# Value products of an attention kernel in two groups of sixteen key tiles, with eighteen places for probabilities

### What does this kernel compute?

```python
th = conv1x1(feature_map, w_theta)      # B, 64, 4096
ph = conv1x1(feature_map, w_phi)
g  = conv1x1(feature_map, w_g)
score  = softmax(einsum('bcn,bcm->bnm', th, ph), axis=-1)      # 4096 x 4096
lat    = einsum('bnm,bcm->bnc', score, g).reshape(B, L, H, W)
sa_out = gamma_sa * conv1x1(lat, w_o) + feature_map
enc    = conv1x1(sa_out, w_theta)
score2 = softmax(einsum('bcn,bcm->bnm', enc, concepts.T), axis=-1)   # 4096 x 256
lat2   = einsum('bnm,bcm->bnc', score2, concepts.T).reshape(B, L, H, W)
out    = gamma_moca * conv1x1(lat2, w_o) + sa_out
```

### What does the change do?

`AV`, the number of key tiles in a group of value products, goes from 8 to 16, so that the groups stand at tiles 15 and 31. VectorE makes its additions at the same places of its program (`t % AV == AV - 1`), and so they move from tiles 7, 15, 23 and 31 to 15 and 31. `NE`, the places for probabilities, goes from 16 to 18, and a function gives the place of a tile: tiles 2 to 15 and 18 to 31 share places 0 to 13; tiles 0, 1, 16 and 17 have a place each. ScalarE's waits before it writes a place follow that. TensorE waits once before a group for its last probabilities, where it waited before each tile.

```diff
-NE = 16
-AV = 8
+NE = 18
+AV = 16
+def slot(t):
+    return t + 14 if t < 2 else t - 2 if t < 16 else t if t < 18 else t - 18
...
             def exp_scores(b, j, t):
-                n = (b * BLOCKS + j) * KEYTILES + t
-                started = not (isinstance(n, int) and n < NE)
+                kb = b * BLOCKS + j
+                n = kb * KEYTILES + t
                 act.wait_ge(scores_ready, n + 1)
-                if started:
-                    kb, u = (b * BLOCKS + j, t - NE) if t >= NE else (b * BLOCKS + j - 1, t - NE + KEYTILES)
+                ago, u = (1, t) if slot(t) >= 14 else (1, t + 16) if t < 16 else (0, t - 16)
+                if ago == 0 or not (isinstance(kb, int) and kb == 0):
                     if u in DVE_TILES:
-                        act.wait_ge(probs_added, kb * DVE_SUMS + DVE_TILES.index(u) + 1)
+                        act.wait_ge(probs_added, (kb - ago) * DVE_SUMS + DVE_TILES.index(u) + 1)
                     else:
-                        act.wait_ge(pool_added, kb * len(POOL_TILES) + POOL_TILES.index(u) + 1)
-                    act.wait_ge(probs_used, n - NE + 1)
-                nc.scalar.activation(probs[:, t % NE, :], score_bank[t % NS][:, :], ACT.Exp).then_inc(probs_ready, 1)
+                        act.wait_ge(pool_added, (kb - ago) * len(POOL_TILES) + POOL_TILES.index(u) + 1)
+                    act.wait_ge(probs_used, (kb - ago) * KEYTILES + u + 1)
+                nc.scalar.activation(probs[:, slot(t), :], score_bank[t % NS][:, :], ACT.Exp).then_inc(probs_ready, 1)
...
                     if t % AV == AV - 1:
                         if t == AV - 1:
                             pe.wait_ge(sums_folded, kb + FIRST)
+                        pe.wait_ge(probs_ready, kb * KEYTILES + t + 1)
                         for u in range(t - AV + 1, t + 1):
-                            pe.wait_ge(probs_ready, kb * KEYTILES + u + 1)
                             half = slice(64 * (u % 2), 64 * (u % 2) + 64)
-                            mm(sum_bank[half, :], values[:, u, :], probs[:, u % NE, :], start=u < 2,
+                            mm(sum_bank[half, :], values[:, u, :], probs[:, slot(u), :], start=u < 2,
                                stop=u >= KEYTILES - 2).then_inc(probs_used, 1)
```

More of the change, by code:

```diff
@@ L495, in add_share @@
                         pool.wait_ge(probs_added, kb * DVE_SUMS)
-                    nc.gpsimd.tensor_tensor(pool_total[:, :], probs[:, 0, :], probs[:, 1, :], ALU.add)\
+                    nc.gpsimd.tensor_tensor(pool_total[:, :], probs[:, slot(0), :], probs[:, slot(1), :], ALU.add)\
                         .then_inc(pool_added, 2)
@@ L499, in add_share @@
                 pool.wait_ge(pool_added, kb * len(POOL_TILES) + POOL_TILES.index(t))
-                nc.gpsimd.tensor_tensor(pool_total[:, :], pool_total[:, :], probs[:, t % NE, :], ALU.add)\
+                nc.gpsimd.tensor_tensor(pool_total[:, :], pool_total[:, :], probs[:, slot(t), :], ALU.add)\
                     .then_inc(pool_added, 1)
@@ L793, in add_share @@
                         dve.wait_ge(probs_added, kb * DVE_SUMS)
-                    nc.vector.tensor_tensor(dve_total[:, :], probs[:, DVE_TILES[0] % NE, :],
-                                            probs[:, DVE_TILES[1] % NE, :], ALU.add).then_inc(probs_added, 2)
+                    nc.vector.tensor_tensor(dve_total[:, :], probs[:, slot(DVE_TILES[0]), :],
+                                            probs[:, slot(DVE_TILES[1]), :], ALU.add).then_inc(probs_added, 2)
                     return
                 dve.wait_ge(probs_added, kb * DVE_SUMS + DVE_TILES.index(t))
-                nc.vector.tensor_tensor(dve_total[:, :], dve_total[:, :], probs[:, t % NE, :], ALU.add)\
+                nc.vector.tensor_tensor(dve_total[:, :], dve_total[:, :], probs[:, slot(t), :], ALU.add)\
                     .then_inc(probs_added, 1)
```

### What did one profiled run look like?

One profiled execution on the slowest core, in us unless ns is written; L12 is line 12 of the kernel. 1 busy time (PEld: TensorE's weight loads), 2 busy tenths in 40 slices (PEclk: granted clock), 3 DMA queues, 4 the chain that ended last, 5 costly groups with the idle time before them and its releaser, 6 DMA issues.

```text
span 3541.7 us, 57777 instructions
## 1 busy us (share of the span) xinstructions
PE 3324.4 (94%) x14568; PEld 2023.3 (57%) x14568; DVE 2548.4 (72%) x3752; ACT 1746.9 (49%) x3017; POOL 2387.2 (67%) x1732
## 2 busy tenths in 40 slices
PE   6999899998999989999999989999999999999974
PEld 5555555556555565554655556555555556555532
DVE  6788477765788568885788847887578866788643
ACT  4455455555455554554555545555445555455531
POOL 2788657773777837777477765777557784777832
PEclk9999999999999999999999999999999999999976
DMA  4000211004222242222322223222332223222288
GB/s 143 11 14 10 70 53 25 23 11 129 54 80 81 67 145 77 81 74 75 120 75 80 78 92 96 81 80 78 113 99 79 80 74 99 70 81 81 66 259 264
DMA packets 252709, 298.04 MB, mean 84 GB/s; under 512 B 116496, under 2 KB 117008, under 8 KB 252432
## 3 DMA queue, kind: packets, MB, share of 16 engines
q1 hardware_dynamic: 252432, 294.94, 28.0%
HBM read 185.71 MB, written 84.00 MB: 76 GB/s over the span
## 4 chain that ended last, share of the span: by engine, by line
PE 85%; DVE 5%; issue 5%; DMA 2%; POOL 2%; ACT 1%; DVEq 0%; SPq 0%; ACTq 0%; POOLq 0%
PE sum_bank L1129 25%; PE score_bank L1001 13%; PE score_bank L1003 13%; PE max_bank L936 12%; PE score_bank L966 4%; PE side_bank L966 3%; PE side_bank L1055 3%; DVE tile_max L748 2%; PE side_bank L954 1%; PE side_bank L1070 1%; PE side_bank L1072 1%; POOL pool_total L500 1%; PE max_bank L929 1%; PE side_bank L1018 1%; PE side_bank L1050 1%
## 5 line engine op out<-in xcount | busy, mean ns | idle before, releaser
L500 POOL TENSOR_TENSOR pool_total<-pool_total,probs 128x512 f32<-128x512 f32 x1408 | 1907.4, 1355 | 351.4 <-ACT probs L613 231.4
L748 DVE TENSOR_REDUCE tile_max<-max_bank 128x1 f32<-128x512 f32 (+1 forms) x1920 | 1296.9, 688 | 471.1 <-PE max_bank L936 426.7
L613 ACT ACTIVATE probs<-score_bank 128x512 f32<-128x512 f32 x2048 | 1155.0, 598 | 766.8 <-PE score_bank L1003 710.8
L1129 PE MATMUL sum_bank<-probs,values 128*64 128x512 f32 x4096 | 935.4, 598 | 0.0
L1001 PE MATMUL score_bank<-queries,keys_high 128*128 (+1 forms) x2048 | 844.3, 412 | 21.7 <-ACT probs L613 12.0
L1003 PE MATMUL score_bank<-queries_shift,keys_low 128*128 128x512 f32 x2048 | 816.0, 398 | 0.0
L936 PE MATMUL max_bank<-keys_high,search_q 128*128 128x512 f32 x1792 | 779.4, 435 | 20.2 <-DVE tile_max L748 15.0
L1129 PEld LDWEIGHTS sum_bank<-probs,values 128*64 128x64 f32 x4096 | 271.4, 136 | 531.6 <-issue 468.7
L936 PEld LDWEIGHTS max_bank<-keys_high,search_q 128*128 128x128 f32 x1792 | 338.8, 189 | 282.7 <-issue 139.4
L1001 PEld LDWEIGHTS score_bank<-queries,keys_high 128*128 128x128 f32 x2048 | 391.1, 191 | 182.1 <-issue 67.9
L798 DVE TENSOR_TENSOR dve_total<-dve_total,probs 128x512 f32<-128x512 f32 x384 | 430.4, 1121 | 61.4 <-ACT probs L613 52.9
(11 more groups left out here) (162 smaller groups left out, 3087.8 us busy)
## 6 DMA issues: line engine op xcount, KB each, us to landing
x_in<-in_x SPq DMA_DIRECT2D x64, 1024.0 KB, 5.3
resid<-in_x SPq DMA_DIRECT2D x56, 1024.0 KB, 5.4
out<-resid SPq DMA_DIRECT2D x56, 1024.0 KB, 4.2
search_q<-queries SPq DMA_DIRECT2D x64, 256.0 KB, 4.4
lat_in<-lat_scratch SPq DMA_DIRECT2D x120, 128.0 KB, 3.0
mix_in<-lat_scratch SPq DMA_DIRECT2D x112, 128.0 KB, 3.2
mix_in<-clat_scratch SPq DMA_DIRECT2D x112, 128.0 KB, 3.2
queries_shift<-queries SPq DMA_DIRECT2D x64, 128.0 KB, 4.3
```

The costliest lines, as they stand in the source:

```text
L500: nc.gpsimd.tensor_tensor(pool_total[:, :], pool_total[:, :], probs[:, t % NE, :], ALU.add)\
L613: nc.scalar.activation(probs[:, t % NE, :], score_bank[t % NS][:, :], ACT.Exp).then_inc(probs_ready, 1)
L748: nc.vector.reduce_max(out, searched[:, :], AX.X).then_inc(max_taken, 1)
L1129: mm(sum_bank[half, :], values[:, u, :], probs[:, u % NE, :], start=u < 2, stop=u >= KEYTILES - 2).then_inc(probs_used, 1)
```

### How fast was the old version?

| what | value |
|---|---|
| time, median of 3 runs (lowest to highest) | 3540.78 us (3540.41 to 3543.1) |
| the profiled execution's own time, and its span | 3543.5 us, 3541.7 us |
| busy: TensorE, VectorE, GpSimd, ScalarE | 94%, 72%, 67%, 49% |
| mean granted clock of TensorE | 0.972 |
| chain that ended last: TensorE, of it the value products (L1129) | 85%, 25% |
| value products (L1129): instructions, busy time | 4096, 935.4 us |
| searches (L936): instructions, busy time, idle before | 1792, 779.4 us, 20.2 us |
| maxima (L748, VectorE): instructions, mean of one | 1920, 688 ns |
| first score product (L1001), idle before | 21.7 us |

### What did the forecast say?

The prediction took TensorE to bound the attention blocks, with no idle time in the stretch read. Its terms summed as 3541 - 32 + 54 + 8 = 3571 us; it predicted 3569 us, range 3535 to 3592.

### Did it help?

The kernel now needs 1.4% more time.

The kernel after takes 3591.23 us (median of 4 runs, 3582.61 to 3594.39), the kernel before 3540.6 us (3540.22 to 3543.1): ratio 1.0138, 95% interval 1.0119 to 1.0156, about 50 us slower. The profiled execution of after took 3582.61 us (span 3580.8), the quickest of its four. The mean granted clock was 0.975 in it and 0.973 to 0.974 in the other three, 0.972 in the profiled one of before. So the pair of traces shows 39 us of the difference; at equal clocks it is 44 us (after 3582.61 at 0.975, before 3536.8 to 3540.3) to 50 us (3592.3 and 3594.4 at 0.973, before 3543.0 to 3544.6).

A forecast was written before the change was run, and what follows sets the result against it.

The forecast's parts named there:

- The gain: Attention blocks on TensorE: two value-product groups fewer in each of 64 blocks, 0.25 us each, 128 x 0.25 = 32 us gained.
- The wait before the encoding: Tile 8: without tile 7's group, TensorE waits 1.1 us for VectorE's normalised result in 49 blocks, 54 us lost.
- The first block of each batch: 25 maxima in the first sixteen tiles outlast TensorE's searches and scores; 1 us on each of eight, 8 us lost.
- the places of probabilities: Probability places stay free: reuse is still sixteen tiles or more behind; no cost put in the sum.
- The other side: VectorE, without additions, ends its chain before the encoding; no wait, only 32 us gained, 3509 us; chance of faster 0.17.

### Why was the prediction right in direction and wait, and short by 22 us?

The prediction was 3569 us (its sum gave 3571), range 3535 to 3592; measured were 3591 us, just inside: two of the four executions, 3592.34 and 3594.39 us, lie beyond the range. That the range held is in part luck, since a term of some 20 us was missing.

**The main cause.** The value products of tiles 0 to 7 and 16 to 23 had covered slower work of other engines, and without them TensorE, which sets the pace of these blocks, waits. In the two traces its idle time rises by 75 us, while its busy time falls by 36 us (by 26.5 against the same kernel with groups of eight, profiled at the same mean clock). 51.6 us of the waiting stand before the concept encoding (49 times 1.05 us, for VectorE's normalisation), 18.9 us before the first score of a next block (for the shift row's way through memory), 5.2 us before searches. With groups of eight in the same kernel it took 3541 us, as before the change; with only the group at tile 7 taken away 3581, with only the one at tile 23 taken away 3618.

**The gain, predicted 32 us: about right.** The term was 0.25 us for each of 128 groups saved. From one group of a block to the same of the next, the kernel before took 44.59 us:

```profile
1807.81 3.65 PE L1129 MATMUL sum_bank<-probs,values 128*64 128x512 f32 x16
...
1852.40 3.65 PE L1129 MATMUL sum_bank<-probs,values 128*64 128x512 f32 x16
```

and the kernel after 45.17 us (timelines, TensorE):

```profile
1814.69 7.09 PE L1137 MATMUL sum_bank<-probs,values 128*64 128x512 f32 x32
...
1859.86 7.09 PE L1137 MATMUL sum_bank<-probs,values 128*64 128x512 f32 x32
```

That is 0.58 us more with a wait of 1.15 us in it, so 0.57 us less work, 0.29 us for each of two groups, or 36 us if all 64 blocks were like this one. Over the whole kernel it is less: with groups of eight put back and the same mean clock TensorE was busy for 3315.0 us, against 3288.5, which is 26.5 us. Nor is the gain even: with only the group at tile 7 gone such a block took 0.17 us less work, with only that at tile 23 gone 0.13. The Trainium skill says under "TensorEngine Tiling (Array Packing)", Key Properties, that changing the tiling mode drains TensorE. The trace agrees that something is paid at each change between 128x128 and 128x64 products, 0.10 us going in and 0.11 us going out, and it is small: a tenth of a microsecond each. Whether it is a drain the trace doesn't tell.

**The wait before the encoding, predicted 1.1 us in 49 blocks, 54 us: right,** 49 waits of mostly 1.15 us, 51.6 us. Laying VectorE's chain, as measured, against TensorE's, as measured, with the group taken out, gave the wait to a tenth. The reason that went with it, that the encoding needs the normalised result, was wrong: the encoding reads the batch before. It waits because it writes the side bank out of which the row sum is read, and its wait is for the product behind the row sum. In the trace of the kernel after the row sum of one block ends at 1829.13 and the product at 1829.90, so a wait for the row sum alone would let the encoding start about 0.8 us sooner; that wasn't tried. What the comparison didn't give is what the wait is worth. With the encoding two tiles later these waits were gone and the time fell only from 3591 to 3577 us, since the searches then waited 48.9 us for maxima instead of 20.2, and TensorE's idle time in all fell by 16 us. As the traces read, the cause is that VectorE spends 1.46 us on the normalisation, while only two banks hold searches that wait for it, and that nothing of TensorE's long enough stands there. With each maximum 0.13 us shorter as well (a quarter of the columns left out) the time was 3545 us; what that edit brings to the kernel before wasn't measured.

**The first block of each batch, predicted 8 us: wrong in place.** I put it on the dense searches of the first block, 25 maxima in its first sixteen tiles. The waits for maxima there stay at 2.1 us in each of batches 1 to 7, in both traces. The 5.2 us that are new are all in batch 0, about 0.9 us in six blocks after the first: it has no encoding to wait at, and the search behind the normalisation waits instead. That 8 us stood in the sum for something that cost 5.2 elsewhere was luck.

**The step that was missing: the shift row.** I asked of the group at tile 7 what it had covered, and not of the one at tile 23. For the places of probabilities I checked the distances; for the row that must be back from memory within eight tiles I didn't. In batch 0, where no side work stretches the block, TensorE waits 17.7 us for it in seven blocks. Behind the three longest waits (3.3 to 3.7 us) the clock falls from 2.4 to 1.2 GHz; over the batch 10.2 us were lost to it against 6.8 before (the granted clock summed over windows of 10 us). With the 5.2 us before searches, and some 4 us of switches saved, that is the 22.5 us that batch 0 lost (375.1 to 397.6 us). With the row sent four tiles earlier batch 0 took 374.7 us (3.4 us of it lost to the clock), though the whole kernel fell only from 3591 to 3582 us. So the sum had nothing where 18.9 us of waits and 3.4 us of clock stood. That this is just the size of the miss is partly chance: the other terms were each off by 2 to 6 us, and the profiled execution was 9 us quicker than the median.

The Trainium skill puts the fixed cost of a transfer that GpSimd issues at about 2 us (DMA: Bandwidth & Descriptors, Anatomy of one DMA); the two here are issued by SyncE. Twice that, an estimate, would be 4 us for the round trip and would have fitted into the 5.6 us of eight tiles at 0.70 us each. The trace differs: 1.4 to 3.2 us from the issue of the store to that of the load, and 4.3 to 5.1 us on to the score product, 5.7 to 8.3 us in the seven blocks of batch 0; the trace of this kernel decides.

**The clock and the profiled pair.** The traces differ by 39 us and the medians by 50 us, since the profiled execution of after had the highest mean clock of its four (0.975) and that of before the lowest seen of that kernel (0.972). A thousandth of it goes with 2 to 4 us in these runs. Against the kernel after with groups of eight put back, which was profiled at 0.975 too, the difference is 43 us (3539.85 and 3582.61).

**The other side.** The other outcome that the prediction named was 3509 us, the gain alone: VectorE, rid of its addition at tile 7, would be done in time. It was rid of it, and the row sum started at 1828.45, right behind a maximum begun at 1827.84, but from there the chain takes 1.45 us, and TensorE had no more than two tiles of work beside the maximum and the chain.

### What carries over to other kernels?

When a long piece of work of the bounding engine is moved, list every exchange between engines that ran beside it, at the old place: the normalisation, the bank hand-over, and the round trip through memory each have a deadline of their own. A wait that stands first in line isn't the whole price: remove it in thought and look at what would wait next on the same engine. Look at the batches or phases in which the optional work is missing, too; there the same distance in tiles is the shortest in time.

### What did the runs show of the hardware that I had not expected?

- 2 KB from SBUF to memory and back to one partition took 5.7 to 8.3 us from the first issue to the product that needs it, in the seven blocks of batch 0; the longest was 162.32 to 170.61, 3.2 us of it until the second issue.
- Four loads of 128 KB ahead of a store of 2 KB on SyncE's queue held it up by 1.1 us, and the store then took 3.0 us until its load could be issued, instead of 1.8 (with only the group at tile 23 gone, and in the kernel after, the same block).
- Two changes that overlap in what they hide don't add up: taking away the group at tile 7 cost 39 us, the one at tile 23 76 us, both together 50 us.
- After a wait of 3.68 us TensorE's clock was at 1.2 GHz, with steps of 0.42 us for 0.23, at a cost of 1.7 us; after waits of 1.15 us in steady blocks, and after waits of 1.9 us in batch 0, it stayed at 2.4 GHz.
